# Second half on an earlier schedule: routing every 36 ticks, experts from tick 322, token gathers from tick 535

### What does this kernel compute?

```
x = x + layernorm(attention(layernorm(x)))
x = x + layernorm(ffn(layernorm(x)))

def ffn(flat):                      # flat: 4096 tokens x 512
    scores = softmax(flat @ Wr + router_bias)          # 64 experts
    topk_scores, topk_idx = top_k(scores, 4)           # renormalised to sum 1
    pos = place of each (token, pick) in its expert's list, in token order
    valid = pos < 128                                  # CAP
    xb[expert, pos] = flat[token]                      # 64 x 128 x 512
    yb = (silu(xb @ Wg[e]) * (xb @ Wu[e])) @ Wd[e]     # hidden width 128
    out[token] += w * valid * yb[expert, pos]          # 4 picks per token
    hs = silu(flat @ Sg[s]) * (flat @ Su[s])           # 2 shared experts, hidden 512
    return out + sum_s hs[s] @ Sd[s]
```

### Which lines change?

The routing starts at tick 16 and takes a group every 36 ticks. Its offsets within a group stay but for the statistics, root and norm, which come one tick later. The first expert stands 54 ticks behind the last group's placing, at tick 322, and the last at 511. The combining starts at tick 535, with 6 ticks a tile, its last tile at 721 instead of 734. The gathered rows of the experts go into the four tiles of `h2` instead of three buffers of their own. The load of x1 is issued ahead, right behind the store of h2. The `acc` loads stand at ticks of their own, none before the shared part of its group is stored. GpSimd issues the add to the output ahead of the gathers of the last tile of a batch, not behind them, and reloads hT twice inside the combining instead of once.

```diff
...
 
 
 EARLY = 3
-R_UNITS = 6
-E_UNIT = 48
 
 
 def shared_parts(Sg, Su):
...
     SPAN = UNITS * TICKS
     LAST = NG - 1
     WEIGHTS_AT = [TICKS * u + 7 for u in (1, 2, 3)]
-    R0, R_EVERY = 3 * TICKS, R_UNITS * TICKS
+    R0, R_EVERY = 2 * TICKS, 36
     r_at = [None] + [R0 + R_EVERY * (g - 1) for g in range(1, NG)]
-    RESIDUAL, STATS, ROOT, NORM, TRANS, PARTS_AT, LOGITS, PICKS_AT, EXPS, PLACES = 0, 4, 7, 8, 16, 24, 26, 27, 32, 36
-    E0 = E_UNIT * TICKS
+    RESIDUAL, STATS, ROOT, NORM, TRANS, PARTS_AT, LOGITS, PICKS_AT, EXPS, PLACES = 0, 5, 8, 9, 16, 24, 26, 27, 32, 36
+    E0 = r_at[LAST] + PLACES + 54
     E_EVERY = 3
     e_at = [E0 + E_EVERY * e for e in range(NE)]
-    C0 = e_at[-1] + 6
-    C_EVERY = 5
+    C0 = e_at[-1] + 24
+    C_EVERY = 6
     c_at = [C0 + C_EVERY * n for n in range(NT)]
     END = NG * SPAN
 
...
             cell_f = rb("cell_f", [P, PICKS], F32)
 
 
-        SLOTS, XG = 4, 3
+        SLOTS, XG = 4, GT
         with ExitStack() as experts:
             eb = lambda n, s, d: experts.enter_context(nc.sbuf_tensor(n, s, d))
             w_gu = [eb(f"w_gu{s}", [P, 2, KC, F], F32) for s in range(SLOTS)]
             w_d = [eb(f"w_d{s}", [P, C], F32) for s in range(SLOTS)]
-            xg = [eb(f"xg{s}", [P, C], F32) for s in range(XG)]
             y = [eb(f"y{s}", [P, C], F32) for s in range(2)]
             xT = [eb(f"xT{s}", [P, C], F32) for s in range(2)]
+            xg = [h2[:, s, :] for s in range(XG)]
             silu_e = [eb(f"silu_ex{s}", [P, P], F32) for s in range(2)]
             aT_e = [eb(f"aT_ex{s}", [P, P], F32) for s in range(2)]
 
...
                 sp.wait_ge(y_done, e + 1)
                 sp.dma_start(y_v[e], y[e % 2][:]).then_inc(y_out[e % 2], DMA)
 
-            def load_group(g):
-
+            def load_x(g):
                 if g > 1:
                     sp.wait_ge(x1_out, (g - 1) * DMA)
+                    sp.wait_ge(h2_ready, (g - 1) * GT)
                 sp.dma_start(x1[:], x_v[g]).then_inc(x_in, DMA)
+
+            def load_norm(g):
                 sp.wait_ge(hT_psum, g * GT)
                 if g > 1:
                     sp.wait_ge(h2_out, (g - 1) * DMA)
...
             sp.wait_ge(consts, 1)
             sp.dma_start(tok_dram.rearrange("(p a) b -> p (a b)", p=P), empty[:].rearrange("p a b -> p (a b)")
                          ).then_inc(emptied, DMA)
-            load_group(1)
+            load_x(1)
+            load_norm(1)
             for k in range(END):
                 g, u, j = unit_of(k)
                 if k == WEIGHTS_AT[0]:
...
                 for r in group_at(k, TRANS - 1):
                     sp.wait_ge(h2_ready, r * GT)
                     sp.dma_start(h2_v[r], h2[:]).then_inc(h2_out, DMA)
+                    if r < LAST:
+                        load_x(r + 1)
                 for r in group_at(k, PARTS_AT):
                     sp.wait_ge(hT_done, (r + 1) * GT)
                     sp.dma_start(hT_dram[r], hT_r[:].rearrange("p h k c -> p (h k c)").bitcast(F32)).then_inc(hT_out, DMA)
                     if r < LAST:
-                        load_group(r + 1)
+                        load_norm(r + 1)
                 if g < LAST and u >= HC and j == TICKS - 1:
                     t = u - HC
                     sp.wait_ge(out_done, g * GT + t + 1)
...
                     if e + SLOTS < NE:
                         load_weights(e + SLOTS)
                     store_y(e)
-                if k == e_at[-1] + 6:
+                if k == C0 - 6:
 
                     sp.wait_ge(y_psum, NE)
                     for s in range(2):
                         sp.wait_ge(y_out[s], NE // 2 * DMA)
                     load_acc(0)
                     load_acc(1)
-                for n in tile_at(k, 12):
-                    c = n // GT
-                    if n % GT == GT - 1 and c + 2 < LAST:
-                        load_acc(c + 2)
+                for c in range(2, LAST):
+                    if k == max(c_at[GT * (c - 1) - 1] + 18, SPAN * (c + 1)):
+                        load_acc(c)
             for s in range(2):
                 sp.wait_ge(acc_out[s], (LAST + 1) // 2 * DMA + s * DMA)
 
...
             def gather(e):
                 if e >= XG:
                     pool.wait_ge(x_psum, e - XG + 1)
-                pool.indirect_dma_start(xg[e % XG][:], None, h2_dram, bass.IndirectOffsetOnAxis(ap=tok_tab[:, e, 0:1], axis=0),
+                pool.indirect_dma_start(xg[e % XG], None, h2_dram, bass.IndirectOffsetOnAxis(ap=tok_tab[:, e, 0:1], axis=0),
                                         bounds_check=N - 1, oob_is_err=False).then_inc(rows_in[e % XG], DMA)
 
             pool.wait_ge(emptied, DMA)
...
                 for r in group_at(k, PLACES + 5):
                     scatter(r)
 
+            pool.wait_ge(h2_out, LAST * DMA)
+            pool.wait_ge(hT_psum, NG * GT)
             for s in range(XG):
-                pool.memset(xg[s][:], 0.0).then_inc(cleared, 1)
+                pool.memset(xg[s], 0.0).then_inc(cleared, 1)
             pool.wait_ge(scattered, NG * PICKS * DMA)
             pool.dma_start(tok_tab[:].rearrange("p e b -> p (e b)"), tok_dram.rearrange("(c e) b -> c (e b)", c=CAP)
                            ).then_inc(table, DMA)
             pool.wait_ge(table, DMA)
-            pool.wait_ge(h2_out, LAST * DMA)
             pool.wait_ge(cleared, XG)
             for e in range(XG):
                 gather(e)
...
             pool.wait_ge(y_psum, NE)
             for s in range(2):
                 pool.wait_ge(y_out[s], NE // 2 * DMA)
-            refill = min(n for n in range(NT) if c_at[n] >= SPAN * (LAST - 1) + HC * TICKS) + YG
+            refill = {}
+            for g in range(1, NG):
+                due = SPAN * (g - 1) + HC * TICKS
+                if due > e_at[-1]:
+                    refill[min(n for n in range(NT) if c_at[n] >= due) + YG] = g
             for n in range(NT):
-                if n == refill:
-                    load_hT(LAST)
+                if n in refill:
+                    load_hT(refill[n])
+                if n % GT == GT - 1 and n // GT >= 1:
+                    g = n // GT - 1
+                    accumulate(BATCHES[g][-1] + 1, BATCHES[g], acc_out[g % 2])
                 if n >= YG:
                     pool.wait_ge(summed, n - YG + 1)
                 for k in range(TOP):
...
                     pool.indirect_dma_start(yg[n % YG][:, k, :], None, y_dram,
                                             bass.IndirectOffsetOnAxis(ap=cell[:, n // GT, i:i + 1], axis=0),
                                             bounds_check=CELLS - 1, oob_is_err=False).then_inc(yg_in[n % YG], DMA)
-                if n % GT == GT - 1 and n // GT >= 1:
-                    g = n // GT - 1
-                    accumulate(BATCHES[g][-1] + 1, BATCHES[g], acc_out[g % 2])
             for tiles in TAIL:
                 accumulate(tiles[-1] + 1, tiles, acc_out[LAST % 2])
 
...
                     pe.wait_ge(logitT_ready, NG)
                     pe.wait_ge(hT_done, NG * GT)
                 for kc in range(KC):
-                    last = pe.transpose(ps[:, BANK_X, kc * P:(kc + 1) * P], xg[e % XG][:, kc:C:KC], ident[:])
+                    last = pe.transpose(ps[:, BANK_X, kc * P:(kc + 1) * P], h2[:, e % XG, kc:C:KC], ident[:])
                 last.then_inc(x_psum, 1)
 
             def expert_hidden(e):
```

### What did one profiled run look like?

One profiled execution on the slowest core, in us unless ns is written; L12 is line 12 of the kernel. 1 busy time (PEld: TensorE's weight loads), 2 busy tenths in 40 slices (PEclk: granted clock), 3 DMA queues, 4 the chain that ended last, 5 costly groups with the idle time before them and its releaser, 6 DMA issues. The chain is left out here.

```text
span 1867.2 us, 26771 instructions
## 1 busy us (share of the span) xinstructions
PE 1644.9 (88%) x8992; PEld 1114.7 (60%) x8992; DVE 999.9 (54%) x2170; ACT 827.5 (44%) x1012; POOL 599.5 (32%) x877
## 2 busy tenths in 40 slices
PE   5989999799997999979968999997999999956675
PEld 4753357433674336733346887876888888844454
DVE  5865349653595536945457566661222222177584
ACT  2557745677356774577623333331222222123232
POOL 0004410145002440035414554344112112177772
PEclk8989999999998999989979999998999999988888
DMA  3010000200002000021045465635879888666753
GB/s 113 1 46 1 0 1 12 80 1 0 2 12 80 1 0 1 23 91 68 23 141 209 174 220 186 248 136 163 250 250 301 254 248 290 202 178 178 212 104 47
DMA packets 101710, 212.25 MB, mean 114 GB/s; under 512 B 17537, under 2 KB 17665, under 8 KB 99808
## 3 DMA queue, kind: packets, MB, share of 16 engines
q1 hardware_dynamic: 76864, 156.49, 23.4%
q0 software_dynamic: 24736, 54.30, 11.9%
HBM read 157.52 MB, written 72.55 MB: 123 GB/s over the span
## 5 line engine op out<-in xcount | busy, mean ns | idle before, releaser
L328 POOL TENSOR_TENSOR probs<-probs,tri 128x128 f32<-128x128 f32 x512 | 229.0, 472 | 697.5 <-ACT probs L505 695.6
L505 ACT ACTIVATE probs<-ps_att,tau_sb 128x1024 f32<-128x1024 f32 (+1 forms) x320 | 338.5, 1116 | 119.0 <-PE ps_att L415 118.5
L440 PE MATMUL ps_att<-probs,v_now 128*33 128x512 f32 (+3 forms) x1536 | 285.5, 501 | 0.5
L745 DVE COPY sums<-ps_att 33x512 f32<-33x512 f32 x128 | 87.9, 687 | 236.2 <-PE ps_att L440 234.2
L69 PE MATMUL ps_ffn<-hT_now,weights 128*128 128x512 f32 x384 | 175.8, 458 | 36.9 <-DVE prod_sh L1489 33.9
L415 PE MATMUL ps_att<-qT,kT 128*128 (+4 forms) x768 | 165.8, 337 | 31.3 <-ACT probs L505 26.2
L1120 POOL DMA_INDIRECT tok<-pair,cell x128 | 142.0, 1109 | 118.0 <-DVE cell L1546 81.5
L69 PE MATMUL ps_att<-weights,hT_hi 128*128 128x512 f32 x384 | 164.5, 428 | 8.2 <-issue 6.0
L440 PEld LDWEIGHTS ps_att<-probs,v_now 128*33 128x33 f32 x1536 | 77.7, 112 | 156.7 <-issue 127.9
L1181 POOL DMA_INDIRECT yg<-y_all,cell x128 | 141.5, 1106 | 71.2 <-issue 41.2
L415 PEld LDWEIGHTS ps_att<-qT,kT 128*128 (+1 forms) x768 | 62.4, 99 | 163.6 <-issue 105.0
(11 more groups left out here) (182 smaller groups left out, 2928.3 us busy)
## 6 DMA issues: line engine op xcount, KB each, us to landing
w_gu<-in_L_ffn_Wg SPq DMA_DIRECT2D x64, 256.0 KB, 3.8
w_gu<-in_L_ffn_Wu SPq DMA_DIRECT2D x64, 256.0 KB, 4.3
w_d<-in_L_ffn_Wd SPq DMA_DIRECT2D x64, 256.0 KB, 5.0
y_all<-y SPq DMA_DIRECT2D x64, 256.0 KB, 5.1
hT<-hT_route SPq DMA_DIRECT2D x7, 2048.0 KB, 7.5
hT_now<-hT POOLq DMA_DIRECT2D x7, 2048.0 KB, 8.5
xb<-in_L_attn_x SPq DMA_DIRECT2D x4, 2048.0 KB, 8.6
norm<-att SPq DMA_DIRECT2D x16, 512.0 KB, 2.8
```

The source lines that it names most:

```text
L328: last = pool.tensor_tensor(block_at, block_at, tri[:], ALU.mult)
L440: last = pe.matmul(ps[s * ODD:s * ODD + VW, BANK_SUM + f, col:col + n * P], v_now[:, slot, s, kb, :], probs[:, (2 * g + s) % GROUPS, at:at ...
L505: act.activation(probs[:, i % GROUPS, 0:width], ps[:, (i % 2) * GB:(i % 2 + 1) * GB, :].rearrange("p a b -> p (a b)")[:, 0:width], ACT.Exp ...
L745: dve.tensor_copy(sums[rows, f * BANK:(f + 1) * BANK], ps[rows, BANK_SUM + f, :]).then_inc(sums_done, 1)
```

### How long did it take before?

| what | value |
|---|---|
| median time of 3 runs | 1863.1 us |
| profiled execution | 1868.92 us, span 1867.2 us |
| TensorE matmul busy | 1644.9 us (88%) |
| VectorE busy | 999.9 us (54%) |
| ScalarE busy | 827.5 us (44%) |
| GpSimd busy | 599.5 us (32%) |
| mean DMA rate | 114 GB/s |

### What was expected?

TensorE was to bound up to the last expert, then GpSimd's gathers. First gather at 1583 us (42 and 13.1 us gained, 3 lost), plus 187, 42 and 4 us: span 1816 us; predicted time 1813 us, range 1796 to 1834.

### Faster or slower?

New time over old: 1.0089, so slower.

The changed kernel takes 1882.1 us (median of 5 runs, 1876.5 to 1886.3) against 1863.6 us (median of 5). The ratio is 1.0089, with a 95% interval of 1.0062 to 1.0115: slower by 0.9%, where 1813 us had been forecast. The span of the profiled execution grew from 1867.2 to 1884.4 us.

What follows compares the result with a forecast made beforehand.

Steps and rivals of the forecast that it cites:

- token wait: Ahead of the first expert: TensorE's 13.1 us wait for the first gathered tokens goes, with 54 ticks instead of 36.
- tighter routing: Routing ahead of the experts: 3 us set as a loss, since its VectorE chains may hold up a product.
- the first step: Experts and first gather move forward: experts end at tick 514 instead of 576, 61 ticks of 0.69 us, 42 us.
- the forecast had 52 us: First gather of the combining: to move forward from 1635 to about 1583 us.
- priced at 233 us: First gather to the end: about 187 us for 32 tiles, then 42 us as before and about 4 us more.
- 4 us had been foreseen: Behind the last combined tile: about 4 us more, as four to five ticks of hidden work are left there.
- The strongest way to slower: From the gathers on: clock stays at 1.2 GHz, 233 ticks take 298 us, kernel some 1900 us; slower overall 0.03.

### Why was the prediction wrong?

The forecast was 1813 us, faster with a chance of 0.95. The kernel became slower, 1882.1 against 1863.6 us. It rested on one sum: the experts and the gathers start 42 us earlier since 61 ticks of TensorE's work move from ahead of them to behind them (the list says 62, 0.7 us more), a 13 us token wait goes, 3 us are lost to tighter routing, and the combining takes as long as before. The direction failed at the first step. The span of the changed kernel, 1884.4 us, lies 68 us above the 1816 us that the sum gave. By the profiles some 30 us of it are a stand of TensorE ahead of the experts, 24 us the routing and 14 us the combining.

**The first expert was to start some 50 us earlier; it started 4.2 us later.** (A second profile, of a kernel with the same program up to there, has it 2.9 us earlier.) This is the main cause. The change put the end of the routing at tick 268, and with it, at tick 270, the point at which SyncE waits for GpSimd to clear the row buffers, ahead of the experts' first weights. From tick 263 to 287 the same queue has to store the four tiles of group 2's shared output. The last three of these stores stood behind a wait of 22.8 us and behind twelve loads. ScalarE waited 34.6 us for the landed store before it copied out a tile, the gate of group 3 stood behind that copy, the product behind the gate, and TensorE stood still for 24.9 us. With only these weight loads moved 18 ticks down SyncE's list, behind the stores, the kernel took 1854.5 us: 27.5 us less, and 0.7% faster than the kernel before (ratio 0.9934, 0.9916 to 0.9953). Those two were timed in different sessions; between two kernels of one session, both with the adds to the output behind the gathers, the same move gave 23.0 us (1877.4 to 1854.4). So this one place in a queue turns the sign. The Trainium skill, page "DMA: Bandwidth & Descriptors", section "Anatomy of one DMA — SWDGE (gpsimd) path", says that a semaphore wait happens on the issuing sequencer before dispatch; the trace agrees, as the 22.8 us stand in SyncE's own list and the store was issued only at 1260.9 us, right behind the last weight load, while its tile had been ready since 1235.8 us at the latest, when ScalarE's wait for the landing began.

The kernel before has the same wait (22.3 us, and ScalarE waited 28.0 us for a store). There TensorE's one long wait at this point was the 13.1 us for tokens, and none followed from the late store; what the queue's wait cost there was not tried. The prediction had a term for the wait that TensorE paid for in the trace of before, and none for a wait that it did not pay for. It never asked what stands behind a moved wait in the same queue.

**Tighter routing was priced at 3 us; it cost some 27.** With the weight loads moved, the first gather of the combining came at 1602.3 us, 27.7 us earlier than in the kernel before (the first expert 25.8 us), where the forecast had 52 us: 24 us more than the 3 foreseen. The step took a tick for 0.69 us of TensorE's time in whatever spacing. Between the token scatters of two groups it was 39.0 us before and 34.9 us changed, where 12 ticks of 0.69 us less would have given 30.7. With 40 ticks a group it was 35.1 us, as it was with 36 ticks and the weight loads moved. So a group of routing takes 35 us at either spacing, and the shorter one is not followed; at 40 ticks, where 8 ticks of 0.69 us less than before would give 33.5, it nearly is. In the program the norm load, residual, statistics, norm, transposes, logits, picks and places of a group follow each other on four engines and by DMA. The norm load, which waits for the buffer of the group before and takes 11 to 13 us, is 8.5% of the chain from 960 to 1240 us at 36 ticks and at most 3.0% at 40. That points at the loop through this one buffer, but no run changed it, so what sets the 35 us stays open. TensorE's idle time between 960 and 1240 us rose from 8.3 to 27.5 us, and the granted clock fell from 0.99 to 0.93. The last group was placed 23 us earlier (scatters from 1232.9 instead of 1255.9 us), not 55.

**The token wait was to vanish, and did** (13.1 us before, none in the changed kernel, 1.5 us with the weight loads moved). It was no gain on top of the 42 us: an expert cannot begin ahead of its tokens, and these came only 26 us earlier in the run with the weight loads moved, where TensorE and the tokens arrived together.

**The combining was priced at 233 us from its first gather to the end; it took 252.2.** It was 237.2 us before, since its first gather was at 1630.0 us, 5 us ahead of the one read as the first in the chain. The row at 1825.1 us, read as the last combined tile, is a product of the shared experts; the last gather was issued only at 1827.6 us. 7.9 us were lost between first and last gather (205.5 instead of 197.6) and 7.2 us behind the last one (46.8 instead of 39.6); of the latter 4 us had been foreseen. GpSimd stood 17.7 us ahead of the adds in the changed kernel, but, with the weight loads moved, putting the adds back behind the gathers left the time where it was (1854.4 instead of 1854.5 us), as the waits went over to the gathers (14.8 us). So the place of the adds does not pace the combining. What does is not shown. TensorE has 233 ticks left from the first gather on instead of 189, 44 more or about 30 us at 0.69 us a tick (an estimate), and it stood idle for 66.7 us of the combining instead of 87.9. So part of these ticks may have filled idle time and part made the combining longer. That the gathers alone do not set the end is seen with the routing every 40 ticks: the first gather came 8.6 us later than with 36 (weight loads and adds moved in both), and the kernel took only 2.9 us longer.

**The strongest way to slower was named wrongly.** A clock that stays at 1.2 GHz through the combining was to give 1900 us. The granted clock was 0.88 from 1640 to 1840 us, higher than the 0.81 that the kernel before had from 1630 to 1830. TensorE was busier there, as argued (149.5 of 200 us against 126.7). Most of the loss lay ahead of the experts.

### What carries over to other kernels?

When work moves along a static schedule, every wait moves with it, and whatever shares its queue stands behind it. List for each queue what follows each moved wait, above all in a DMA-issuing queue that serves two streams, and put the wait that may take long behind the transfers another engine needs soon. Before a periodic stage is squeezed, measure the time from one round to the next beside what its spacing alone would give. Here 36 and 40 ticks both gave 35.1 us a group, and at 36 TensorE stood idle 11 us longer.

### What did the runs show of the hardware?

A store of 256 KB can be late twice. It was issued late, and issued behind twelve loads of 256 KB each it took 9.4 us to land, where the stores of this kind took 2.8 us as a median in the kernel before. And a stand of 24.9 us was paid again in the clock: the first dozen matmuls behind it, until 1279.9 us, ran at 0.43 us each, the 1.2 GHz level, where 0.23 us is the pace at 2.4 GHz. That is some 3 us more, an estimate from these two paces, and goes with the first expert's start, which came 30.0 us earlier without the stand.
